# Attention on one core: the row maximum as the bias of sixteen exponents, in a new order of turns

## The chip, the cores and the metric

One core of a Trainium2 chip. TensorE (PE) multiplies matrices, VectorE (DVE), ScalarE (ACT) and GpSimd (POOL) work on tiles, SyncE (SP) issues transfers. Each engine takes its instructions in the order in which they were written and waits on semaphores. The metric is the device time of one execution in microseconds; the kernel before took 3493.25 us in the median of three runs (3489.05 to 3494.21).

## The reference

Input `x` is 32 batches of 64 tokens of 1024 columns. Two layers follow each other; the change is in the first half of the first one:

```python
w = weights[subjects]                              # one 64x64 matrix per batch, out of 32
x_m = einsum('bct,bcd->bdt', x, w)                 # mixes the 64 tokens of a batch
q, k, v = x_m @ Wq, x_m @ Wk, x_m @ Wv             # 32 heads of 32 for q, 8 for k and v
q, k = rope(q), rope(k)
scores = q @ k.T / sqrt(32), causal                # 64 x 64 for each batch and head
ctx = softmax(scores) @ v
x = x + ctx @ Wo
```

What follows is a mixture of experts with a gated dense layer, a SwiGLU with low-rank adapters, a sparse product, a long convolution and a second expert layer. None of that is touched.

## The kernel before

The kernel runs four stages in a row: `stage_attention`, `stage_moe`, `stage_swiglu`, `stage_tail`. In `stage_attention` the 2048 tokens are four groups of 512 (`NTB`), eight batches each (`GU`). The activations are kept transposed, with the channel on the partition, and in two parts, a high one rounded to `fp32r` and a low one with the rest; each weight chunk too. A product (`product`, L522) is one chunk of 128 output columns for 512 tokens: eight blocks of three matmuls, high by high, low by high, high by low, 24 in all. Per group there are

- 8 mixes (`mixing`, L506), whose results ACT copies as the high part (L349) and DVE subtracts for the low part (L442);
- 12 chunks `("qkv", gr, j)`: two of keys, two of values, eight of queries. DVE rotates keys and queries (`rope`, L428 to L433), ACT copies the values (L352), TensorE turns them (`turn_values`, L533) and ACT places them (`place_values`, L365);
- 8 output chunks `("wo", gr, j)`, added to the residual on DVE (L449).

For each of the 32 batches there is one softmax over a tile of 128 x 1024, that is 16 blocks of 64 columns for each partition: `scores` (L544), the causal mask added out of PSUM (L456), the maximum of each block (L459), its subtraction (L460), one exponent over the whole tile on ACT (L372), sum, reciprocal and division on DVE (L462 to L464), `turn` (L556: eight transposes), a copy by ACT (L378), `weighted` (L566), and the high and low part of the context (ACT L383, DVE L470). A batch's keys are laid out in blocks, one for each of four heads, in `kblk`; POOL makes them by a multiplication with a mask of zeros and ones (`block_keys`, L313).

The order is written out by hand (`attention_order`). A turn `u` has two lists of products and mixes that fill it; on TensorE it is: transposes of batch u-1, scores of batch u, first list, weighted values of batch u-1, second list. DVE runs the whole softmax of batch u at the start of its turn, then reads the lists' banks. The turns of the last group, 24 to 31, have one output chunk each; most others have two chunks.

Every chunk loads its weights (`load_w`, 512 KB) when the product three places before it has ended; ACT casts the high part (`high_w`, L343) and POOL subtracts for the low part (`low_w`, L305), both two chunks ahead. SP issues all transfers, with the mixing matrices of a group as eight loads at an address read from memory (`load_mix`, L256). Results of products lie in three PSUM banks in turn, so a product waits until the result three before it is read (`bank_free`).

Of the kernel before, what the change touches and what calls it, by code (L numbers as in the profile page):

```python
# [6 lines left out]
F32 = mybir.dt.float32  # L7
# [6 lines left out]
P = 128  # L14
# [27 lines left out]
for _name, _w in (("ident", P), ("flip", P), ("causal", SEQ), ("headblk", GRP), ("cos", SEQ), ("sin", SEQ),  # L42
                  ("iota8", E), ("rank8", E), ("iota64", CLUST), ("own2", 8), ("own4", 16), ("half", 4)):
    COLS[_name] = (_at, _at + _w)
    _at += _w
# [3 lines left out]
def constants():  # L49
# [11 lines left out]
    put("headblk", p[:, None] // HD == np.arange(GRP)[None, :])  # L61
# [55 lines left out]
def attention_order():  # L117

    start = [("mix", 0, f) for f in range(KC)]
    for j in range(12):
        start.append(("qkv", 0, j))
        if 4 <= j:
            start.append(("mix", 1, j - 4))
        if j in (5, 7):
            start.append(("v", 0, (j - 5) // 2))
    turns = []
    for gr in range(NTB):  # L130
        first, second = [[] for _ in range(KC)], [[] for _ in range(KC)]
        chunks = [("qkv", gr + 1, j) for j in range(12)] if gr + 1 < NTB else []
        out = [("wo", gr - 1, j) for j in range(KC)] if gr else []
        if gr == 0:
            first[0] = chunks[0:2]
            counts = (2, 2, 2, 1, 1, 1, 1)
            at = 2
        elif gr + 1 < NTB:
            mix = [("mix", gr + 1, f) for f in range(KC)]
            first[0] = mix[0:1]  # L140
            second[0] = mix[1:2]
            for j in range(3):
                second[0] += [out[j], mix[j + 2]]
            for j in range(3, 6):
                first[1] += [out[j], mix[j + 2]]
            first[1] += out[6:]
            second[1] = chunks[0:1]
            counts = (0, 2, 2, 2, 2, 2, 1)
            at = 1
        else:  # L150
            second[0] = out[0:1]
            for u in range(1, KC):
                first[u] = out[u:u + 1]
            counts, at = (), 0
        for u, n in enumerate(counts):
            first[u + 1] += chunks[at:at + min(n, 1)]
            second[u + 1] += chunks[at + 1:at + n]
            at += n
        assert at == len(chunks)
        for part in first, second:  # L160
            for u in range(KC):
                for j, half in ((5, 0), (7, 1)):
                    if ("qkv", gr + 1, j) in part[u]:
                        part[u].insert(part[u].index(("qkv", gr + 1, j)) + 1, ("v", gr + 1, half))
        turns += list(zip(first, second))
    return start, turns, [("wo", NTB - 1, j) for j in range(KC)]


def stage_attention(nc, g):
# [6 lines left out]
    with ctx:  # L176
# [3 lines left out]
        start, turns, end = attention_order()  # L180
# [12 lines left out]
        prob = sb("prob", [P, 2, 4 * GRP, SEQ])  # L193
        probT = sb("probT", [P, 2, 2, TB])
        top = sb("top", [P, 2, 4 * GRP])
        den = sb("den", [P, 2, 4 * GRP])
# [6 lines left out]
        const_in = sem("const_in"); id_in = sem("id_in"); x_in = [sem(f"x_in{k}") for k in range(2)]; mix_in = sem("mix_in")  # L203
# [3 lines left out]
        s_full = sem("s_full"); s_read = sem("s_read"); sub_done = sem("sub_done"); exp_done = sem("exp_done"); p_done = sem("p_done")  # L207
        t_full = sem("t_full"); t_out = sem("t_out"); pv_full = sem("pv_full"); ctx_hi = sem("ctx_hi"); ctx_lo = sem("ctx_lo"); x1_done = sem("x1_done")
        chain = sem("a_chain")
# [3 lines left out]
        order = list(start)  # L213
        for u, (a, b) in enumerate(turns):
            order += [("t", u - 1)] * (u > 0) + a + b
        order += [("t", BATCH - 1)] + end
# [28 lines left out]

        @block.sync
        def _(sp):
# [4 lines left out]
            def load_mix(gr):  # L252
                for b in range(GU):
                    h = b % 2
                    m = sp.value_load(mix_id[0:1, GU * gr + b:GU * gr + b + 1], min_val=0, max_val=31)
                    sp.dma_start(mix[h * SEQ:(h + 1) * SEQ, b // 2, h * SEQ:(h + 1) * SEQ],  # L256
                                 g["mix_w"][bass.ds(m, 1), :, :].rearrange("a c d -> (a c) d")).then_inc(mix_in, 16)

            def load_w(n):
                kind, gr, j = WEIGHT[n]  # L260
                sp.dma_start(wr[:, n % NW, :, :], g["attn_w"][j + (12 if kind == "wo" else 0)]).then_inc(w_in[n % NW], 16)
# [13 lines left out]
            load_mix(0)  # L275
# [3 lines left out]
            for i in range(NR):  # L279
                load_res(i)  # L280
            for n, w in enumerate(WEIGHT):
                sp.wait_ge(pj_full, BANK[w] + 1)
                if n + NW < len(WEIGHT):
                    load_w(n + NW)
                gr = {("qkv", 0, 0): 1, ("qkv", 1, 0): 2, ("qkv", 2, 0): 3}.get(w)
                if gr:
                    for half in range(2):
                        load_x(gr, half)
                    load_mix(gr)
# [12 lines left out]
        def _(pool):  # L302
            def low_w(n):
                pool.wait_ge(w_hi, n + 1)
                nc.gpsimd.tensor_tensor(wl[:, n % NW, :, :], wr[:, n % NW, :, :], wh[:, n % NW, :, :].bitcast(F32), ALU.subtract).then_inc(w_lo, 1)  # L305

            def block_keys(u):
                gr, b = u // GU, u % GU
                if u >= 3:
                    pool.wait_ge(s_full, 2 * (u - 2))  # L310
                for kc in range(2):
                    pool.wait_ge(rope_done, roped(gr, kc))
                    nc.gpsimd.tensor_tensor(kblk[:, u % 3, kc, :, :], kT[:, gr % 2, kc, None, b * SEQ:(b + 1) * SEQ].to_broadcast([P, GRP, SEQ]),  # L313
                                            cst(g, "headblk")[:, :, None].to_broadcast([P, GRP, SEQ]), ALU.mult).then_inc(k_blocked, 1)

            def follow(work):
                for w in work:
                    if w[0] in ("qkv", "wo") and WAT[w] + 2 < len(WEIGHT):
                        low_w(WAT[w] + 2)

            nc.gpsimd.memset(mix[:, :, :], 0.0).then_inc(mix_zero, 1)
            low_w(0)
            low_w(1)
            nc.gpsimd.memset(vblk[:, :, :, :, :], 0.0).then_inc(v_zero, 1)
            pool.wait_ge(const_in, 16)
            follow(start)
            block_keys(0)
            for u, (a, b) in enumerate(turns):
                if (u + 1) % GU:
                    block_keys(u + 1)  # L330
                follow(a)
                follow(b)
                if u + 1 < BATCH and (u + 1) % GU == 0:
                    block_keys(u + 1)
            follow(end)

        @block.scalar
        def _(act):
            def high_w(n):
                act.wait_ge(w_in[n % NW], 16 * (n // NW + 1))  # L340
# [14 lines left out]
            def place_values(w):  # L355
# [3 lines left out]
                if gr == 0:  # L359
                    act.wait_ge(v_zero, 1)  # L360
# [8 lines left out]

            def exponent(u):  # L370
                act.wait_ge(sub_done, u + 1)
# [2140 lines left out]
```

## Time and profile before

| | us |
|---|---|
| median of three runs | 3493.25 |
| the profiled execution | 3496.19 |
| its span, first to last instruction | 3494.6 |
| last product of the attention stage begins | 718.9 |
| first product of the attention stage begins | 28.1 |

Over the whole span TensorE is busy in 94%, DVE in 51%, ACT in 22%, POOL in 21%; the mean granted clock is 0.962 of 2.4 GHz. Times in the rows are counted from the start of the span. Matmuls overlap, so what an item costs on TensorE is read from its start to the start of the next one, not from its duration. In brackets stands how long an engine was idle before an instruction and what ended that.

### The profile page before, as it was taken

To read this page: it belongs to the slowest core of one execution; us is meant where nothing else is said; L and a number is where in the kernel's file an instruction comes from. 1 tells how busy PE (TensorE), PEld (TensorE's weight loads), DVE (VectorE), ACT (ScalarE), POOL (GpSimd) and SP (SyncE) were. 2 spreads that over 40 slices of the span, in tenths; PEclk is the share of its full clock that TensorE was granted. 3 is DMA by queue.
4 is the path that set the end of the run, shared out by engine and by line. 5 is a ranking of instruction groups with operands and counts; after the bars stand their busy time and mean duration, and the time that the engine had idled before them with its cause. 6 is when DMAs were issued, how large, how long until landed. Compare 5 with 4: busy or idle time off the path is not lost. (4 is left out here: it accounts for less than half of the span.)

```text
span 3494.6 us, 43238 instructions
## 1 busy us (share of the span) xinstructions
PE 3291.5 (94%) x16777; PEld 2783.9 (80%) x16777; DVE 1781.5 (51%) x2334; ACT 761.8 (22%) x1006; POOL 726.7 (21%) x484
## 2 busy tenths in 40 slices
PE   7989897879998899999999999999999789999999
PEld 6768785658887788888888788888888667889999
DVE  2766667513422455555555655555555494333222
ACT  2323232221100422222212421222221222320000
POOL 3423343204200311111112511111111362000000
PEclk9989998889999899999999799999999789999999
DMA  3314232267321522222223632222322323343332
GB/s 130 98 45 135 70 106 61 86 224 243 126 94 60 150 68 73 68 68 67 72 68 91 174 77 68 68 74 68 77 68 67 120 95 94 97 157 97 121 109 73
DMA packets 249767, 340.92 MB, mean 98 GB/s; under 512 B 71476, under 2 KB 168884, under 8 KB 247092
## 3 DMA queue, kind: packets, MB, share of 16 engines
q1 hardware_dynamic: 245524, 315.68, 30.9%
q0 software_dynamic: 4128, 23.60, 2.2%
q8 instruction: 85, 1.39, 0.2%
q14 instruction: 30, 0.25, 0.0%
HBM read 305.37 MB, written 57.44 MB: 104 GB/s over the span
## 5 line engine op out<-in xcount | busy, mean ns | idle before, releaser
L1417 DVE TENSOR_TENSOR swiglu_y_acc<-swiglu_y_acc,swiglu_d_ps 128x512 f32<-128x512 f32 x704 | 479.1, 686 | 571.9 <-PE swiglu_d_ps L1524 548.5
L1522 PE MATMUL swiglu_gu_ps<-swiglu_xh,swiglu_wts 128*128 128x512 f32 (+1 forms) x1504 | 572.4, 383 | 27.0 <-DVE swiglu_xl L1399 26.7
L1524 PE MATMUL swiglu_gu_ps<-swiglu_xh,swiglu_wts 128*128 128x512 f32 (+1 forms) x1504 | 566.4, 379 | 0.0
L1523 PE MATMUL swiglu_gu_ps<-swiglu_xl,swiglu_wts 128*128 128x512 f32 (+1 forms) x1504 | 566.2, 378 | 0.0
L1189 POOL TENSOR_TENSOR swiglu_wts<-swiglu_raws,swiglu_wts 32x1024 fp32r<-32x1024 f32 x88 | 216.7, 2463 | 1081.7 <-ACT swiglu_wts L1263 1081.7
L1522 PEld LDWEIGHTS swiglu_gu_ps<-swiglu_xh,swiglu_wts 128*128 128x128 f32 (+1 forms) x1504 | 279.8, 186 | 79.7 <-DVE swiglu_xl L1399 16.3
L1524 PEld LDWEIGHTS swiglu_gu_ps<-swiglu_xh,swiglu_wts 128*128 128x128 f32 (+1 forms) x1504 | 279.9, 186 | 57.5
L1523 PEld LDWEIGHTS swiglu_gu_ps<-swiglu_xl,swiglu_wts 128*128 128x128 f32 (+1 forms) x1504 | 280.3, 186 | 50.7 <-issue 0.2
L305 POOL TENSOR_TENSOR attn_wl<-attn_wr,attn_wh 128x1024 fp32r<-128x1024 f32 x80 | 194.4, 2433 | 458.8 <-ACT attn_wh L343 458.8
L1522 PE MATMUL swiglu_d_ps<-swiglu_ph,swiglu_wts 128*128 128x512 f32 x672 | 270.4, 402 | 7.1 <-DVE swiglu_y_acc L1417 7.1
L1524 PE MATMUL swiglu_d_ps<-swiglu_ph,swiglu_wts 128*128 128x512 f32 x672 | 263.3, 392 | 0.0
L1523 PE MATMUL swiglu_d_ps<-swiglu_pl,swiglu_wts 128*128 128x512 f32 x672 | 262.3, 390 | 0.0
L1303 ACT CAST swiglu_ph<-swiglu_prod 128x512 fp32r<-128x512 f32 x84 | 52.1, 621 | 668.4 <-DVE swiglu_prod L1422 668.4
L1389 DVE TENSOR_TENSOR swiglu_wts<-swiglu_raws,swiglu_wts 128x1024 fp32r<-128x1024 f32 x86 | 175.7, 2043 | 19.4 <-ACT swiglu_wts L1260 19.4
L1297 ACT ACTIVATE swiglu_silu<-swiglu_gu_ps 128x512 f32<-128x512 f32 x84 | 50.2, 597 | 488.0 <-PE swiglu_gu_ps L1524 488.0
L2343 PE MATMUL sparse_aux_ps<-sparse_x,conv_toep 128*128 128x256 f32 (+7 forms) x1024 | 152.2, 303 | 3.3 <-DVE sparse_x L2177 2.5
L2343 PEld LDWEIGHTS sparse_aux_ps<-sparse_x,conv_toep 128*128 128x128 f32 x1024 | 148.8, 191 | 7.4 <-DVE sparse_x L2177 2.9
L1522 PEld LDWEIGHTS swiglu_d_ps<-swiglu_ph,swiglu_wts 128*128 128x128 f32 x672 | 126.7, 189 | 31.2 <-DVE swiglu_y_acc L1417 9.2
L2298 PE MATMUL sparse_out_ps<-conv_yh,conv_wb 128*128 128x256 f32 x512 | 149.5, 292 | 0.0
L1524 PEld LDWEIGHTS swiglu_d_ps<-swiglu_ph,swiglu_wts 128*128 128x128 f32 x672 | 126.4, 188 | 28.0
L522 PE MATMUL attn_pj_ps<-attn_act1h,attn_wh 128*128 128x512 f32 x352 | 143.7, 408 | 1.5 <-issue 1.5
L2300 PE MATMUL sparse_out_ps<-conv_yh,conv_wb 128*128 128x256 f32 x512 | 144.7, 283 | 0.0
(372 smaller groups left out, 6333.0 us busy)
## 6 DMA issues: line engine op xcount, KB each, us to landing
swiglu_raws<-in_WguT SPq DMA_DIRECT2D x86, 512.0 KB, 4.0
attn_wr<-in_attn_w SPq DMA_DIRECT2D x80, 512.0 KB, 3.8
swiglu_raws<-own_lora_b SPq DMA_DIRECT2D x264, 128.0 KB, 4.0
conv_toep<-krev SPq DMA_DIRECT2D x32, 1024.0 KB, 5.6
swiglu_raws<-in_WdT SPq DMA_DIRECT2D x44, 512.0 KB, 3.7
moe_x<-own_x SPq DMA_DIRECT2D x8, 2048.0 KB, 12.1
own_lora_b<-in_lora POOLq DMA_DIRECT2D x32, 352.0 KB, 3.0
attn_x_tok<-in_x SPq DMA_DIRECT2D x8, 1024.0 KB, 6.8
```

The lines of the kernel that those rows point to most:

```text
L305: nc.gpsimd.tensor_tensor(wl[:, n % NW, :, :], wr[:, n % NW, :, :], wh[:, n % NW, :, :].bitcast(F32), ALU.subtract).then_inc(w_lo, 1)
L522: m = nc.tensor.matmul(pj_ps[:, n % 3, :], a, b[:, k, :], start=k + i == 0, stop=k == C - 1 and i == 2)
L1189: sub(w, raws[64:96, 2 + m, :], w.bitcast(F32), ALU.subtract).then_inc(b_lo, 1)
L1303: nc.scalar.copy(ph[:, n, :], prod[:, n, :]).then_inc(ph_done, 1)
L1389: tt(wts[:, 2 + m, :], raws[:, m, :], wts[:, m, :].bitcast(F32), ALU.subtract).then_inc(gu_lo, 1)
L1417: tt(y, y, d_ps[:, bank, :], ALU.add).then_inc(added, 1)
L1522: mm(out, wh, rh, start=start, stop=False)
L1523: mm(out, wh, rl, start=False, stop=False)
L1524: return mm(out, wl, rh, start=False, stop=stop)
L2298: mm(out, wh, rh, start=start, stop=False)
L2300: return mm(out, wl, rh, start=False, stop=stop)
L2343: ins = mm(aux_ps[:, m % 2, at + d * BATCH:at + W], toep[:, m % 2, h % 2, lo:lo + P], x3[:, 0:KC - d, u], start=d == 0, stop=d == KC - 1)
```

## The change

1. *Exponent.* The maximum of a block is scaled by -(32 ** -0.5) in a 128 x 16 instruction on DVE and enters 16 activations of 64 columns as the bias; the subtraction over the tile is gone. The softmax is in two parts, `shift` (mask, maximum, scaling) and `normalise` (sum, reciprocal, division), which stand at different places of the order. `prob`, `top`, `den` have three buffers.
2. *Order.* One list for all engines. A turn is: transposes of u-1, scores of u+1, weighted values of u-1, exponent of u+1, division of u, and then all fills.
3. *Keys.* ACT copies a batch's keys into the blocks (four copies of 32 partitions) into a tile that POOL has cleared once; these copies follow the exponent of the batch before.
4. *Weights.* Group 0 still casts and subtracts (12 + 8 chunks) and stores both parts to memory; the other 60 chunks load the two parts, 512 KB each.
5. *Mixing matrices.* For group 0 SP, ACT and POOL issue 3, 3 and 2 of the eight loads; for the later groups POOL issues all.

```diff
+    def turn(u, *fills):
+        work = [("t", u - 1), ("s", u + 1), ("pv", u - 1), ("e", u + 1), ("p", u)]
+        for f in fills:
+            work += f
+        return work
+
+    order = mix(0, 0, KC) + qkv(0, 0, 12)
+    order += [("s", 0), ("e", 0)] + qkv(1, 0, 1) + [("s", 1), ("e", 1), ("p", 0)] + qkv(1, 1, 2)
+    order += [("t", 0), ("s", 2), ("pv", 0), ("e", 2), ("p", 1)] + qkv(1, 2, 4)
+    for u in (2, 3, 4):
+        order += turn(u, qkv(1, 2 * u, 2 * u + 2))
+    order += turn(5, qkv(1, 10, 11)) + turn(6, qkv(1, 11, 12), mix(2, 0, 2)) + turn(7, mix(2, 2, 6))
+    for gr in (1, 2):
+        u = KC * gr
+        order += turn(u, mix(gr + 1, 6, KC), wo(gr - 1, 0, 3))
+        order += [("t", u), ("s", u + 2), ("e", u + 2), ("p", u + 1)] + wo(gr - 1, 3, KC) + [("pv", u)] + qkv(gr + 1, 0, 2)
+        for i in (2, 3, 4, 5):
+            order += turn(u + i, qkv(gr + 1, 2 * i - 2, 2 * i))
+        if gr == 1:
+            order += turn(u + 6, qkv(2, 10, 12), mix(3, 0, 2)) + turn(u + 7, mix(3, 2, 6))
         else:
+            order += turn(u + 6, qkv(3, 10, 11))
+            order += [("t", 22)] + qkv(3, 11, 12) + [("pv", 22), ("p", 23), ("t", 23), ("s", 24), ("pv", 23), ("e", 24), ("s", 25), ("e", 25), ("p", 24)]
+            order += wo(2, 0, 1)
+    for u in range(25, BATCH - 1):
+        order += turn(u, wo(2, u - 24, u - 23))
+    order += [("t", 30)] + wo(2, 7, 8) + [("pv", 30), ("p", 31), ("t", 31), ("pv", 31)] + wo(3, 0, KC)
+    return order
...
+        def fresh(n):
+
+            return WEIGHT[n][1] == 0
...
+            def store_w(n):
+                sp.wait_ge(w_lo, made(n))
+                sp.dma_start(g["dram"]["attn_wh"][place(n)].rearrange("p (k n) -> p k n", n=P), wh[:, n % NW, :, :].bitcast(F32)).then_inc(w_st[n % NW], 16)
+                sp.dma_start(g["dram"]["attn_wl"][place(n)].rearrange("p (k n) -> p k n", n=P), wl[:, n % NW, :, :].bitcast(F32)).then_inc(w_st[n % NW], 16)
...
             for n, w in enumerate(WEIGHT):
                 sp.wait_ge(pj_full, BANK[w] + 1)
+                if n + 1 < len(WEIGHT) and fresh(n + 1):
+                    store_w(n + 1)
+                if fresh(n):
+                    sp.wait_ge(w_st[n % NW], 32 * sum(fresh(m) for m in range(n % NW, n + 1, NW)))
                 if n + NW < len(WEIGHT):
                     load_w(n + NW)
...
+            for w in order:
+                if w in (("qkv", 0, 1), ("s", 1), ("s", 11)):
+                    gr = {("qkv", 0, 1): 1, ("s", 1): 2, ("s", 11): 3}[w]
+                    pool.wait_ge(pj_full, BANK["mix", gr - 1, C - 1] + 1)
+                    mix_in_place(pool, gr, range(GU), mix_in_p)
+                if w in WAT and WAT[w] + 2 < len(WEIGHT) and fresh(WAT[w] + 2):
+                    low_w(WAT[w] + 2)
...
+            def block_keys(u):
+                gr, b = u // GU, u % GU
+                act.wait_ge(rope_done, roped(gr, 1))
+                if u >= 3:
+                    act.wait_ge(s_full, 2 * (u - 2))
+                for i in range(GRP):
+                    rows = slice(HD * i, HD * i + HD)
+                    ins = nc.scalar.copy(kblk[rows, u % 3, :, i, :], kT[rows, gr % 2, :, b * SEQ:(b + 1) * SEQ])
+                ins.then_inc(k_blocked, 1)
+
             def exponent(u):
-                act.wait_ge(sub_done, u + 1)
-                nc.scalar.activation(prob[:, u % 2, :, :], prob[:, u % 2, :, :], ACT.Exp, scale=HD ** -0.5).then_inc(exp_done, 1)
+                act.wait_ge(top_done, u + 1)
+                for n in range(4 * GRP):
+                    ins = nc.scalar.activation(prob[:, u % 3, n, :], prob[:, u % 3, n, :], ACT.Exp, bias=top[:, u % 3, n:n + 1], scale=HD ** -0.5)
+                ins.then_inc(exp_done, 1)
...
-                link(nc.vector.tensor_reduce(top[:, u % 2, :], pr, AX, ALU.max))
-                tt(pr, pr, top[:, u % 2, :, None].to_broadcast([P, 4 * GRP, SEQ]), ALU.subtract).then_inc(sub_done, 1)
+                link(nc.vector.tensor_reduce(top[:, u % 3, :], pr, AX, ALU.max))
+                nc.vector.tensor_scalar(top[:, u % 3, :], top[:, u % 3, :], -(HD ** -0.5), None, ALU.mult).then_inc(top_done, 1)
+
+            def normalise(u):
+                pr = prob[:, u % 3, :, :]
                 dve.wait_ge(exp_done, u + 1)
```

`fresh(n)` is true for the chunks of group 0. On ACT the list is followed in the same order: `("t", u)` is the copy of the transposes, `("e", u)` the exponent of batch u and after it `block_keys(u + 1)`, `("pv", u)` the high context; on DVE `("s", u)` is `shift`, `("p", u)` `normalise`, `("pv", u)` the low context.

## Rows read from the trace of the kernel before

**Rows 1.** Windows: us, PE, PEld, DVE, ACT, POOL busy, PEclk, DMA share, GB/s

```profile
16.00:20.00 4.00, 4.00 (x19) 3.70 (x18) 0.00 (x0) 1.44 (x2) 1.44 (x1) 1.00 1.00 372
28.10:108.06 79.96, 76.46 (x369) 64.06 (x369) 29.43 (x56) 19.82 (x29) 29.14 (x14) 0.98 0.32 102
108.06:724.38 616.32, 544.89 (x2576) 437.49 (x2576) 402.52 (x424) 169.22 (x206) 218.24 (x129) 0.93 0.29 89
299.63:382.64 83.01, 83.01 (x410) 66.53 (x408) 72.02 (x81) 27.50 (x35) 33.47 (x21) 1.00 0.32 97
```

**Rows 2.** Waits of PE before 726 us: us in total, times, longest

```profile
PE attn_t_ps L556 <- DVE attn_prob L464: 44.5, 14, 6.3
PE attn_pj_ps L506 <- DMA attn_mix<-in_mix_w: 14.5, 1, 14.5
PE attn_pj_ps L522 <- DVE attn_act1l L442: 11.6, 2, 6.0
```

**Rows 3.** Timeline of PE, steady turns, item starts: start us, us

```profile
286.59 0.39 PE L522 MATMUL attn_pj_ps<-attn_act0h,attn_wh 128*128 128x512 f32 x1
...
292.12 1.08 PE L566 MATMUL attn_pv_ps<-attn_probT,attn_vblk 128*64 128x256 f32 x8
...
293.14 0.50 PE L522 MATMUL attn_pj_ps<-attn_act1h,attn_wh 128*128 128x512 f32 x1
...
298.76 1.03 PE L556 MATMUL attn_t_ps<-const,attn_prob 128*128 128x128 f32 x8
...
299.63 1.89 PE L544 MATMUL attn_s_ps<-attn_kblk,attn_q 128*128 128x256 f32 x8
...
301.17 0.59 PE L522 MATMUL attn_pj_ps<-attn_act1h,attn_wh 128*128 128x512 f32 x1
```

**Rows 4.** Timeline of PE, two transposes one turn apart in one-product turns

```profile
645.25 1.97 PE L556 MATMUL attn_t_ps<-const,attn_prob 128*128 128x128 f32 x8 [2.86 <-DVE attn_prob L464]
...
658.98 1.33 PE L556 MATMUL attn_t_ps<-const,attn_prob 128*128 128x128 f32 x5 [2.86 <-DVE attn_prob L464]
```

**Rows 5.** Timeline of POOL and DVE beside the first of them

```profile
641.77 2.34 POOL L305 TENSOR_TENSOR attn_wl<-attn_wr,attn_wh 128x1024 fp32r<-128x1024 f32 x1 [9.34 <-ACT attn_wh L343]
...
642.34 2.86 DVE L464 TENSOR_TENSOR attn_prob<-attn_prob,attn_den 128x1024 f32<-128x1024 f32 x1
...
649.66 1.23 DVE L456 TENSOR_TENSOR attn_prob<-attn_s_ps,const 128x1024 f32<-128x1024 f32 x1 [3.27 <-PE attn_s_ps L544]
```

**Rows 6.** Source view of L464: duration ns min/median/max, first and last start

```profile
L464 DVE TENSOR_TENSOR attn_prob<-attn_prob,attn_den x32: 1224/2896/3341, 117.3 to 669.8; 128x1024 f32<-128x1024 f32 x32
```

**Rows 7.** Groups by form, ACT and DVE: busy us, mean ns, idle before

```profile
L2097 ACT ACTIVATE sparse_x<-sparse_out_ps,sparse_bias 128x512 f32<-128x512 f32 x32 | 38.8, 1213 | 117.8 <-PE sparse_out_ps L2300 117.8
...
L1297 ACT ACTIVATE swiglu_silu<-swiglu_gu_ps 128x512 f32<-128x512 f32 x84 | 50.2, 597 | 488.0 <-PE swiglu_gu_ps L1524 488.0
...
L383 ACT CAST attn_act0h<-attn_pv_ps 128x512 fp32r<-128x512 f32 x24 | 14.0, 585 | 8.0 <-PE attn_pv_ps L566 7.8
...
L367 ACT COPY attn_vblk<-attn_t_ps 64x128 f32<-64x128 f32 x4 | 1.0, 260 | 0.0
...
L1713 ACT ACTIVATE sparse_dt<-sparse_dt 128x64 f32<-128x64 f32 x1 | 0.3, 256 | 5.1 <-DMA sparse_dt<-in_log_dt 5.1
...
L463 DVE RECIPROCAL attn_den<-attn_den 128x16 f32<-128x16 f32 x32 | 8.1, 253 | 1.1
```

**Rows 8.** Timeline, single rows of SP, ACT, PE and POOL

```profile
3.51 9.34 SPq L256 DMA_DIRECT2D attn_mix<-in_mix_w  x8
...
19.61 1.04 ACT L343 CAST attn_wh<-attn_wr 128x1024 fp32r<-128x1024 f32 x1 [1.12 <-DMA attn_wr<-in_attn_w]
...
20.56 1.07 ACT L349 CAST attn_act0h<-attn_pj_ps 128x512 fp32r<-128x512 f32 x2
...
171.56 1.06 PE L556 MATMUL attn_t_ps<-const,attn_prob 128*128 128x128 f32 x8 [1.41 <-ACT attn_vblk L367]
...
843.25 0.49 POOL L672 DMA_DIRECT2D own_lora_b<-in_lora  x1 [1.06 <-issue]
```

More of the change, by code:

```diff
@@ L117, in attention_order @@
 def attention_order():
[L122 to L149, printed above, removed]
-        else:
[L151 to L165, printed above, removed]
@@ L166, in attention_order, with mix, qkv, wo @@
-    return start, turns, [("wo", NTB - 1, j) for j in range(KC)]
+    def mix(gr, a, b):
+        return [("mix", gr, f) for f in range(a, b)] if gr < NTB else []
+    def qkv(gr, a, b):
+        work = []
+        for j in range(a, b):
+            work.append(("qkv", gr, j))
+            if gr == 0 and j >= 4:
+                work.append(("mix", 1, j - 4))
+            if j in (5, 7):
+                work.append(("v", gr, (j - 5) // 2))
+        return work
+    def wo(gr, a, b):
+        return [("wo", gr, j) for j in range(a, b)]
@@ L179, in stage_attention @@
         TT = TB // P
-        start, turns, end = attention_order()
+        order = attention_order()
         mix_id = sb("mix_id", [1, BATCH], I32)
@@ L471, in context_low @@
                    high[:, :, b * SEQ:(b + 1) * SEQ].bitcast(F32), ALU.subtract).then_inc(ctx_lo, 1)
[L473 removed]
+            for w in order:
                 if w == ("qkv", 0, 0):
                     dve.wait_ge(const_in, 16)
[L476 to L479 removed]
+                if w in BANK:
                     read_bank(w)
[L481 to L487 removed]
+                elif w[0] == "s":
+                    shift(w[1])
+                elif w[0] == "p":
+                    normalise(w[1])
+                elif w[0] == "pv":
+                    context_low(w[1])
         @block.tensor
@@ L568, in weighted @@
                 m.then_inc(pv_full, 1)
-            def work(items):
-                for w in items:
-                    {"mix": mixing, "qkv": product, "wo": product, "v": turn_values}[w[0]](w)
-            for w in start:
+            for w in order:
                 if w == ("v", 0, 0):
                     pe.wait_ge(const_in, 16)
-                work([w])
-            for u, (a, b) in enumerate(turns):
-                if u:
-                    turn(u - 1)
-                scores(u)
-                work(a)
-                if u:
-                    weighted(u - 1)
-                work(b)
-            turn(BATCH - 1)
-            weighted(BATCH - 1)
-            work(end)
+                if w[0] == "mix":
+                    mixing(w)
+                elif w in WAT:
+                    product(w)
+                elif w[0] == "v":
+                    turn_values(w)
+                elif w[0] == "s":
+                    scores(w[1])
+                elif w[0] == "t":
+                    turn(w[1])
+                elif w[0] == "pv":
+                    weighted(w[1])
 def stage_moe(nc, g):
```

170 lines of the change are left out of this document (76 added, 94 removed).

## The prediction

> **What bounds the kernel now.** I read the windows by stage first, then the waits of TensorE, then its timeline in turns of each kind. The change touches only the attention stage, which on TensorE ends at 724.4 us of a span of 3494.6. In the windows [rows 1] the reader is to see three stretches: the twelve products of the first group (28.10 to 108.06), everything behind the first scores (108.06 to 724.38: 616.3 us long, TensorE busy in 544.9 of them at a granted clock of 0.93), and a steady piece of that (299.63 to 382.64) in which TensorE is busy in all 83.01 us at clock 1.00. So the stage is TensorE-bound in places and loses 71 us of idle time and some slow clock in others. The waits [rows 2] say where: 44.5 us before the transposes of the probabilities, for the division L464 on DVE; 14.5 us at the start for the mixing matrices; 11.6 us for the low halves of the mixed activations.
>
> A steady turn shows what the work costs undisturbed [rows 3]: a product of 24 matmuls takes 5.53 (286.59 to 292.12), or 5.62 between two other kinds; the weighted values 1.02 (292.12 to 293.14), the transposes 0.87, the scores 1.54. A turn with two products and nothing late is about 14.8 us. A turn with one product is not limited by TensorE [rows 4]: it lasts 13.73 (645.25 to 658.98), ends in 2.86 of waiting for L464, and the transposes behind the wait last 1.97 instead of 1.03, since the clock falls to its lower level there.
>
> Why is L464 late? In that turn it runs from 642.34 to 645.20, exactly beside POOL's low halves (641.77 to 644.11) and block keys [rows 5]. Its duration is 1224 ns at least and 2896 in the median [rows 6], for one shape, so I price it at 1.22 where POOL has nothing to do (and at 2.9 in rival three). The Trainium skill (SBUF — State Buffer, "SBUF: two separate sides") states that a DVE instruction with two SBUF inputs and a GpSimd instruction that reads SBUF block each other for a whole instruction; the 1224 against 2896 agrees with that.
>
> **The change part by part.** Work on TensorE is the same; its order, what each turn waits for, and three other engines' loads differ.
>
> *Ideal work behind the first scores.* 68 products x 5.53 = 376.0; 32 x (0.87 + 1.54 + 1.02) = 109.8; 16 mixes and 6 turnings of values, taken at the price of the transposes (also eight matmuls of 128 columns), 22 x 0.87 = 19.1. Sum 504.9, against 616.3 now. Products now follow each other directly, so I take 5.53 and not 5.62.
>
> *One exponent.* 16 activations of 128x64 replace one of 128x1024. The nearest row is an exponential of the same shape, 256 ns [rows 7], without a column as bias. Below: ACT instructions overlap by 0.09 (19.61 plus 1.04 against a start at 20.56, [rows 8]), so 0.166 each, 2.7 in all. Above: the only activation with a bias column takes 1213 where one without takes 597 [rows 7]; the whole 616 on top gives 0.872, 14.0 in all. I take the nearest row without overlap: 16 x 0.256 = 4.1. DVE loses a subtraction of 1.22 and gains a 128x16 scaling, at the reciprocal's 0.253 [rows 7]. The Trainium skill (ScalarE: Activation LUTs, "What ACT_TABLE_LOAD costs") speaks against many small activations: a fixed 280 ns each with a bias pointer plus 0.833 per column, with some 93 overlapping. By that an estimate is 16 x 0.24 = 3.9, and the sum would be 2 us lower; no run yet shows the bias at this width.
>
> *The loops of a turn, new order* t(u-1), s(u+1), pv(u-1), then products. From the end of the scores: 0.39 until DVE starts (the last matmul's tail, 1.89 against 1.54 in [rows 3]); masking 1.22, maximum 1.22, scaling 0.25 with gaps, 2.76 together [rows 5, 7]. ACT loop: then exponent 4.1, keys of the next batch (4 copies at 0.26, [rows 7], 1.04), hand-overs 0.1, scores 1.54: 9.9 per turn. DVE loop: 0.39 + 2.76, low context at about ACT's 0.59 to 0.7 [rows 7], division part 1.22 + 0.25 + 1.22 with gaps 2.8, transposes and scores 2.4: 9.1. TensorE with one product: 0.87 + 1.54 + 1.02 + 5.62 = 9.05; with two, 14.5. So two-product turns are covered by TensorE on all sides, and one-product turns go at 9.9, set by ACT, in place of 13.7.
>
> *What is late next*, beyond the 504.9:
> - First turns: the scores of batch 1 wait for keys that stand behind exponent 0 on ACT (0.39 + 2.76 + 4.1 + 1.04 + 0.1 = 8.4 against a product of 5.6: 2.8), the scores of batch 2 likewise 1.5; rotation of the last query chunk 1.0; first transposes 0.45. 5.8.
> - Values are turned last in a turn and ACT must place them before the next transposes: 1.41 as at 171.56 [rows 8], now six times: 8.4.
> - Turn 5, one product: 0.9.
> - Two group borders: four mixes in a row, with ACT reading none before exponent and keys are done (2.4 + 0.39 + 2.76 + 4.1 + 1.04, then read 0.6 and low half 0.7, to 12.1 with hand-overs); the fourth mix, ready at 6.0, lacks a bank: 6.1; then the first output product waits 1.2 for the low context, 0.2 for a bank. 15.0.
> - Batches 22 to 26: the rotation, low context and division of batch 23 with TensorE idle 5.5; batch 25's scores 7.4 behind exponent 24 and its keys; 0.45; 1.5. 14.8.
> - Turns 26 to 30: five times 9.9 - 9.05: 4.5.
> - End: low context, division, transposes, copy, values, context of batch 31 in a row, TensorE idle 7.5.
> Sum 56.9. Six of these are long; a wait of 2.86 now costs the transposes 0.9 and the scores some 0.7 to 1.0 more [rows 4], so I take 2 us of slow clock for each: 12.
>
> *Weights.* 60 of 80 products load high and low halves (1 MB) in place of 512 KB, a cast on ACT and a subtraction on POOL; that frees POOL and 1.04 of ACT per product. One product later they are wanted, two products (11.1 us) after the issue, so 1 MB has time. For the 20 fresh ones SP also stores 1 MB; past the store stand load, cast (1.04) and low half (2.34). With 372 GB/s at full share [rows 1] 1.5 MB take 4.2, so about 10 of 11.1 us are used. In the eight fresh output products, 2 MB each with residuals, 5.6 of 5.53 us: no cover left. I charge 2 us there, bounds 0 and 20.
>
> *Start.* SP issues eight mixing matrices in 9.34 us [rows 8]; now SP, ACT and POOL share them, weights are issued 5.6 earlier, but behind the 2 MB of tokens. I let the second cast, at 19.61 now, start 4.2 earlier and the first product with it. For group 1 POOL issues eight more ahead of its fourth low half: 0.49 + 1.06 each [rows 8], 12.4 us, which makes the fourth product 1.1 late. From the first product to the first scores 79.96 pass now [rows 1] for work of 75.1 (12 x 5.53 + 10 x 0.87); I take 75.1 + 1.1 + 1.8 for stores = 78.0. Net 6.2 earlier at the first scores, bounds -4 and 9.
>
> *Sum.* 504.9 + 56.9 + 12 + 2 = 575.8 against 616.3: 40.5; with 6.2: 46.7. The profiled execution took 3496.19, 1.6 beyond its span and 2.9 above the median of 3493.25; 3496.2 - 46.7 = 3449.5, on the scale of the median 3446.6. **Forecast 3447 us.** Its own range is 3433 to 3463.
>
> **Rivals.**
> 1. *Activations overlap and the bias is free* (0.166). Every place above that stands behind an exponent gains 1.44: 13.8 together, and the loop becomes DVE's 9.1. 3433. For it: the overlap row. Against: no row has it with a bias column at 64 columns.
> 2. *Transfers hold back the fresh products.* The store of a fresh weight and the load behind it share the queues; there is no slack but 1 us. If stores cost 1.3 us more per product than I allow, 20 x 1.3 = 26, with slow clock 30: 3477. For it: only the eight output products lack cover by my own count. Against: 89 GB/s is today's mean [rows 1].
> 3. *POOL's absence does not free DVE.* The division stays 1.7 longer; turns go at 10.8, and it stands in the chain at four borders: 5 x 0.9 + 4 x 1.7 = 11: 3458.
> 4. *ACT becomes the bound of every turn; slower.* With 0.872 per exponent the ACT loop is 5.83 + 14.0 = 19.8, above the 14.5 of two products: 31 x 19.8, and 70 for the last batch and the eight last products (26 + 8 x 5.5), make 684 against 616.3; less 6.2: 3555. It is slower than now from 0.75 us per activation. For it: the 1213 row. Against: that row also writes a spread tile, which I cannot take apart.
>
> **How the numbers follow.** Forecast 0.55, rival one 0.17, two 0.15, three 0.08, four 0.05. Left out at the top are rival four and a part of rival two, at the bottom a part of rival one: range 3423 to 3483. What a measurement can tell from no change is 0.2%, 7 us. All but rival four, and a worse form of rival two, are faster by more: faster 0.93, same 0.02, slower 0.05.
>
> **What would show it.** The attention stage ends on TensorE near 678. The division (L464 now) lasts 1.22 to 1.3 nearly everywhere. The 16 exponents span about 4.1 us from first to last; turns 26 to 30 are 9.9 apart, with the scores waiting for the keys (ACT) and not the transposes for DVE. Two-product turns last 14.5 without idle TensorE. First product near 24, first scores near 102. Wrong would be: TensorE waiting for POOL or a DMA of the halves in the first group or the output products; two-product turns above 15; an exponent group above 6 us.

## The result, and the profile after

The changed kernel takes 3448.61 us in the median of four executions (3446.56 to 3449.69) beside 3493.73 for the kernel before: a ratio of 0.9868, 95% interval 0.9848 to 0.9887. The forecast was 3447, with 3423 to 3483 as its range. The profiled execution took 3449.69, with a span of 3448.0. The head of its page:

```profile
span 3448.0 us, 43732 instructions
PE 3275.7 (95%) x16777; PEld 2767.2 (80%) x16777; DVE 1680.0 (49%) x2334; ACT 830.2 (24%) x1554; POOL 537.7 (16%) x387
```

The windows view, of the stretch from the first scores to the end of attention and of the products of group 0 (same columns as [rows 1]):

```profile
102.17:683.21 581.04, 534.33 (x2578) 426.05 (x2576) 297.62 (x426) 239.09 (x752) 27.98 (x24) 0.96 0.48 161
22.52:102.17 79.65, 76.26 (x369) 64.11 (x369) 34.63 (x55) 18.14 (x30) 28.49 (x18) 0.98 0.73 259
```

Attention ends at 683.2 where it ended at 724.5. Behind the first scores the stretch is 581.0 long and not 616.3; TensorE idles 46.7 of it (71 before), and the clock there is 0.96 instead of 0.93 [rows 1]. VectorE's busy time falls from 402 to 298, GpSimd's from 218 to 28.

TensorE's waits in attention (us in total, times, longest), as [rows 2] before:

```profile
PE attn_s_ps L567 <- issue: 13.6, 10, 6.9
PE attn_pj_ps L526 <- DMA attn_mix<-in_mix_w: 11.5, 1, 11.5
PE attn_pj_ps L526 <- DVE attn_act1l L462: 10.6, 2, 5.3
PE attn_t_ps L580 <- DVE attn_prob L487: 9.1, 2, 5.0
PE attn_t_ps L580 <- ACT attn_vblk L376: 4.2, 3, 1.4
PE attn_t_ps L580 <- ACT attn_vblk L374: 4.1, 3, 1.4
PE attn_pj_ps L545 <- POOL attn_wl L328: 4.0, 2, 3.4
```

The 44.5 us for the division have become 9.1; it is L487 now. In its place stand waits of the scores that end on "issue" (13.6), waits of the mixes at the two group borders (10.6) and of the transposes for the placed values (8.3). One turn with one product, from TensorE's timeline (start, duration, [idle before]):

```profile
569.08 1.03 PE L580 MATMUL attn_t_ps<-const,attn_prob 128*128 128x128 f32 x8
570.45 1.96 PE L567 MATMUL attn_s_ps<-attn_kblk,attn_q 128*128 128x256 f32 x8 [0.33 <-issue]
572.35 1.08 PE L590 MATMUL attn_pv_ps<-attn_probT,attn_vblk 128*64 128x256 f32 x8
```

and ScalarE's timeline beside it:

```profile
570.38 1.01 ACT L399 COPY attn_probT<-attn_t_ps 128x1024 f32<-128x1024 f32 x1
573.48 0.59 ACT L404 CAST attn_act1h<-attn_pv_ps 128x512 fp32r<-128x512 f32 x1 [2.09 <-PE attn_pv_ps L590]
575.17 3.94 ACT L392 ACTIVATE attn_prob<-attn_prob,attn_top 128x64 f32<-128x64 f32 x16 [1.11 <-DVE attn_top L480]
579.02 1.20 ACT L386 COPY attn_kblk<-attn_kT 32x128 f32<-32x128 f32 x4
```

The next transposes start at 578.93, so the turn lasts 9.85 where it lasted 13.73 [rows 4]. The keys of the next batch end at 580.22, and the next scores start at 580.32 after 0.35 of idle: that "issue" wait is the wait for the keys, which stand behind the 16 exponents. The source view of the exponents (durations min/median/max):

```profile
L392 ACT ACTIVATE attn_prob<-attn_prob,attn_top x512: 331/333/350, 108.1 to 618.3; 128x64 f32<-128x64 f32 x171
```

333 ns each and 3.94 for sixteen means that one starts every 0.24. So of two readings in the prediction each was half right: an exponent lasts longer than the 256 of the row without a column [rows 7], and exponents do overlap, by about 0.09 [rows 8].

### The profile page after: what moved, and what is told of

The parts are those of the page before. It is cut to its first block and busy times, and to the rows that moved or that the text cites. A ratio compares the mean times of both kernels' runs of the same rounds, so it can differ in the third digit from the quotient of the medians.

```text
span 3448.0 us, 43732 instructions
## 1 busy us (share of the span) xinstructions
PE 3275.7 (95%) x16777; PEld 2767.2 (80%) x16777; DVE 1680.0 (49%) x2334; ACT 830.2 (24%) x1554; POOL 537.7 (16%) x387
## 3 DMA queue, kind: packets, MB, share of 16 engines
q8 instruction: 85, 1.39, 0.2%
## 5 line engine op out<-in xcount | busy, mean ns | idle before, releaser
L2319 PE MATMUL sparse_out_ps<-conv_yl,conv_wb 128*128 128x256 f32 x512 | 144.7, 283 | 0.0
L1543 PEld LDWEIGHTS swiglu_d_ps<-swiglu_pl,swiglu_wts 128*128 128x128 f32 x672 | 126.6, 188 | 22.0
```

What stands on the lines that cost most here:

```text
L1543: mm(out, wh, rl, start=False, stop=False)
L2319: mm(out, wh, rl, start=False, stop=False)
```

## The experiments

The change has three parts that the runs take apart: the exponents (its title) with the keys, the weights that are stored and loaded back, and the order. A fourth, the issuing of the mixing matrices by three engines, no run undoes by itself. Eight kernels follow, each timed against the kernel before (3494.41 beside the first four, 3493.84 beside the others). Where attention ends is told for each, as it moves less than the whole: the stages behind it, which no kernel here touches, took between 2764 and 2775 us in the ten profiled executions. Each kernel has one profile. Four kernels that are the same up to the first scores start these at 101.7, 102.2, 103.0 and 104.6, so small differences at the end of attention are read beside the stretch that begins with the first scores.

**The title undone.** The changed kernel with the subtraction on VectorE and one exponent:

```diff
-  for n in range(4 * GRP):
-      ins = nc.scalar.activation(prob[:, u % 3, n, :], ..., ACT.Exp, bias=top[:, u % 3, n:n + 1], ...)
+  nc.scalar.activation(prob[:, u % 3, :, :], ..., ACT.Exp, ...)
-  nc.vector.tensor_scalar(top[:, u % 3, :], top[:, u % 3, :], -(HD ** -0.5), None, ALU.mult)
+  tt(pr, pr, top[:, u % 3, :, None].to_broadcast([P, 4 * GRP, SEQ]), ALU.subtract)
```

> The changed kernel with its title undone and nothing else: VectorE subtracts the maximum over 128x1024 again and ScalarE takes one exponent of 128x1024. Theory (the 16 exponents are a cost that the new order absorbs, not the gain): ScalarE's part of a turn falls from 3.94 to about 1.06 us, VectorE's rises by about 1.2. The waits that end on keys behind an exponent shrink: those ahead of scores 1 and 2 (2.45 and 1.29) go, the two borders (5.29 each) and the wait ahead of scores 25 (6.87) shrink by about 2.9 each; the five one-product turns go from 9.87 to about 10.1, since the division ends later. Attention then ends about 11 us earlier than 683.2, at 670 to 676, and the kernel takes about 3438 (3433 to 3446). Rival (moving the subtraction off VectorE is what gained): the subtraction puts 1.2 us on VectorE in each of 32 turns and nothing comes back, attention ends at 690 to 720 and the kernel takes 3456 to 3485.

Measured: 3443.96 us (0.9856, 0.9841 to 0.9871), attention ends at 675.3. TensorE's waits:

```profile
PE attn_t_ps L578 <- DVE attn_prob L485: 14.5, 12, 5.0
PE attn_pj_ps L524 <- DVE attn_act1l L460: 7.6, 2, 3.8
PE attn_s_ps L565 <- issue: 5.7, 2, 5.1
```

The scores' waits fall from 13.6 to 5.7, the borders from 5.3 to 3.8 each; the division comes late by 0.4 in each one-product turn, which lasts 9.93. The borders gave 1.5 and not 2.9: the exponent is 2.9 shorter, but the subtraction of 1.22 is ahead of it. The theory holds: in this order the title's part costs attention 7.9 us (683.2 against 675.3), and 8.8 behind the first scores. The waits are the smaller part of these, as the division's grow from 9.1 to 14.5. The window from the first scores to the end of attention, beside 581.04 and 534.33 in the changed kernel:

```profile
103.01:675.26 572.25, 528.14 (x2578) 420.63 (x2576) 331.66 (x426) 147.22 (x272) 27.31 (x24) 0.98 0.47 164
```

TensorE idles 2.6 less, and is busy for 6.2 less at a clock of 0.98 and not 0.96. On the time itself the intervals of the two kernels overlap. The large gain is not from the title.

**Keys ahead of the exponents.** On ScalarE the copies of the keys of batch u+1 go first:

```diff
   elif w[0] == "e":
+      if w[1] + 1 < BATCH:
+          block_keys(w[1] + 1)
       exponent(w[1])
-  elif w[0] == "e" and w[1] + 1 < BATCH:
-      block_keys(w[1] + 1)
```

> The changed kernel with ScalarE copying the keys of batch u+1 ahead of the exponents of batch u instead of behind them. Theory (the waits marked issue ahead of scores are the key copies queued behind 16 exponents): the waits ahead of scores 1, 2, 25 (2.45, 1.29, 6.87) and of the one-product turns (0.33 to 0.35, 0.89) fall below 0.4 in all except that of scores 25, which stays at what VectorE's and ScalarE's softmax of 24 leaves; a one-product turn takes 9.5 to 9.6 where it took 9.87. Attention ends 11 to 15 us earlier, at 668 to 672, the kernel takes about 3436. Rival (the scores wait for the score banks that VectorE reads, not for keys): the waits stay and the time is within 3 us of 3448.6.

Measured: 3431.89 us (0.9828, 0.9812 to 0.9843), attention ends at 667.5.

```profile
PE attn_t_ps L580 <- DVE attn_prob L487: 9.9, 3, 5.0
PE attn_pj_ps L526 <- DVE attn_act1l L462: 8.1, 2, 4.1
PE attn_pj_ps L545 <- POOL attn_wl L328: 5.1, 1, 5.1
```

The scores' "issue" waits are down to one of 1.84; five one-product turns are 9.29 apart, which is TensorE's own work (0.87 + 1.82 + 1.01 + 5.58). So the keys were what the scores waited for, and TensorE is now the bound of the one-product turns; the turns in which values are turned still wait 1.35 to 1.41 for them to be placed.

**Weights cast anew.** All 80 chunks cast on ScalarE and subtracted on GpSimd, none stored; order, exponents and keys as in the change:

```diff
 def fresh(n):
-    return WEIGHT[n][1] == 0
+    return True
...
-store_w(0)
...
-    if n + 1 < len(WEIGHT) and fresh(n + 1):
-        store_w(n + 1)
...
```

> The changed kernel with its weights part undone: every one of the 80 weight chunks is loaded in 32 bits, cast on ScalarE (1.05 us) and subtracted on GpSimd (2.4 us) as before the change, nothing is stored or loaded back; the order and the exponents stay. Theory (the division was slow because GpSimd worked beside it): GpSimd's 60 more subtractions run beside VectorE, the division's median is back from 1.22 to between 2 and 3 us, and ScalarE carries 1.05 us more per product; one-product turns, at 9.87 with no slack on ScalarE, go to 10.5 to 12, two-product turns stay near 14.7; attention ends 8 to 25 us later, at 691 to 708, the kernel takes 3457 to 3474. Rival (order alone made the gain): division below 1.4, time within 5 us of 3448.6.

Measured: 3444.22 us (0.9857, 0.9842 to 0.9872), attention ends at 678.4. The theory falls, and with it a step of the prediction. The source view of the division, with GpSimd's 80 subtractions back:

```profile
L482 DVE TENSOR_TENSOR attn_prob<-attn_prob,attn_den x32: 1224/1225/1228, 115.2 to 624.1; 128x1024 f32<-128x1024 f32 x32
```

Not one of the 32 is slow. VectorE's and GpSimd's timelines in a one-product turn show why:

```profile
572.52 1.22 DVE L482 TENSOR_TENSOR attn_prob<-attn_prob,attn_den 128x1024 f32<-128x1024 f32 x1
```

```profile
576.70 2.37 POOL L323 TENSOR_TENSOR attn_wl<-attn_wr,attn_wh 128x1024 fp32r<-128x1024 f32 x1 [7.50 <-ACT attn_wh L347]
```

The division is over at 573.74, three us before the subtraction starts; before the change the two started within 0.6 us of each other [rows 5]. The new order, with the exponents as they are, does part them. ScalarE had room for the cast, too: in the changed kernel's turn above it waits 2.09 and 1.11, so its loop is a chain of waits and not full. One-product turns stay at 9.87.

**Exponents of 32 columns.** The same elements in 32 instructions a batch:

```diff
 for n in range(4 * GRP):
-    ins = nc.scalar.activation(prob[:, u % 3, n, :], ...)
+    for c in (slice(0, SEQ // 2), slice(SEQ // 2, SEQ)):
+        ins = nc.scalar.activation(prob[:, u % 3, n, c], ...)
```

> The changed kernel with each of the 16 exponents of 64 columns cut in two of 32 columns: the same elements, 32 instructions. Theory (an exponent's cost is mostly a fixed part, 64 columns add little): one takes about 0.306, the 32 follow each other at about 0.21 and span 6.5 to 7; ScalarE then needs about 11 to 12.5 us in a turn, so the one-product turns go from 9.87 to 12 to 13, the waits ahead of scores 1, 2 and 25 and at the borders grow by about 2.9 each; attention ends about 30 us later, at 705 to 722, the kernel takes 3470 to 3490. Rival (cost goes by columns): 32 exponents span about 4 us and the time is within 4 us of 3448.6.

Measured: 3510.43 us (1.005, 1.0037 to 1.0064), attention ends at 742.2: slower than before the change.

```profile
L393 ACT ACTIVATE attn_prob<-attn_prob,attn_top x1024: 304/307/323, 107.6 to 681.0; 128x32 f32<-128x32 f32 x171
```

```profile
PE attn_s_ps L568 <- issue: 40.7, 11, 9.8
PE attn_pj_ps L527 <- DVE attn_act1l L463: 16.2, 2, 8.3
PE attn_pj_ps L546 <- DVE attn_act1l L463: 6.1, 2, 3.1
```

An exponent of 32 columns takes 307 where one of 64 takes 333, and 32 of them span 6.91: half the columns take off 26 of 333 ns, so the fixed part is most of it. The theory's mechanism holds, its size does not: attention is 59 longer and not 30. The scores' waits go from 13.6 to 40.7, those of the borders from 10.6 to 22.3 with the products behind the mixes; in all TensorE's idle time grows by 42.1 (105.5 against 63.4), and the other 17 are slower work: the granted clock of the stage falls from 0.96 to 0.93, and in the one-product turns the scores last 2.7 to 2.9 where they lasted 1.90. Behind the wait ahead of 627.48 the granted clock is 0.62 over scores and weighted values (to 632.03); it is 1.00 over those of the changed kernel's turn above. An idle stretch was paid for once more in the clock behind it.

**The weights part alone**, on the kernel before: stores and loads of the halves as in the change, and nothing else of it (a cut of the edit).

```diff
 def load_w(n):
+    if fresh(n):
         sp.dma_start(wr[:, n % NW, :, :], ...)
+    else:
+        sp.dma_start(wh[:, n % NW, :, :].bitcast(F32), ...)
+        sp.dma_start(wl[:, n % NW, :, :].bitcast(F32), ...)
```

> The kernel before with the weights part alone: the halves of the 20 weight chunks of group 0 are stored and loaded back for groups 1 to 3, so 60 of 80 casts and 60 of 80 subtractions on GpSimd go; order, keys on GpSimd, VectorE's subtraction and the single exponent stay. In the casting run the new order alone had kept all 32 divisions at 1.22 us, none of them beside a GpSimd subtraction. Theory (in the old order it is GpSimd's weight subtraction beside the division that makes it 2.9, so taking it away would have done as well): the divisions of batches 8 on fall to 1.2 to 1.3, the 14 waits of 2.86 to 2.92 lose about 1.6 each with some slow clock behind them, the stores add 3 to 5 in group 0: attention ends at 690 to 702 (724.5 before) and the kernel takes about 3466 (3458 to 3474). Rival one (GpSimd's two key multiplications of 0.94 slow it as well): the division falls only to about 2 us, attention ends at 703 to 715, the kernel takes 3472 to 3486. Rival two (the order of TensorE's work makes the gain): division 2.9 or waits unchanged, 3490 to 3498.

Measured: 3461.73 us (0.9901, 0.9886 to 0.9916), attention ends at 691.0.

```profile
L494 DVE TENSOR_TENSOR attn_prob<-attn_prob,attn_den x32: 1224/1225/2905, 125.6 to 639.7; 128x1024 f32<-128x1024 f32 x32
```

Three of 32 divisions are still slow, and each has a subtraction of group 0's chunks beside it; the 29 others have none, but for 0.33 us in one, where the division, first to start, keeps its 1.22 and the subtraction takes 2.54. One of the three in the timeline of GpSimd and VectorE:

```profile
209.18 2.34 POOL L335 TENSOR_TENSOR attn_wl<-attn_wr,attn_wh 128x1024 fp32r<-128x1024 f32 x1 [25.99 <-ACT attn_wh L373]
209.74 2.85 DVE L494 TENSOR_TENSOR attn_prob<-attn_prob,attn_den 128x1024 f32<-128x1024 f32 x1
```

The division ends 1.07 after the subtraction does, nearly as if it had begun only then. In the kernel before, 30 of 32 divisions start behind such a subtraction and take 2.85 or more; the other two start ahead of one and take 1.22. The Trainium skill (SBUF — State Buffer, "SBUF: two separate sides") says that of such a pair the one that starts first holds the shared port pair for its whole instruction. All of these cases agree with it.

So one loss had two cures. From the first scores to the end of attention 616.5 us pass before the change and 581.0 after it; with the weights alone and with all the rest alone (the casting run) it is

```profile
115.92:691.02 575.10, 527.52 (x2578) 422.92 (x2576) 337.99 (x426) 113.33 (x148) 54.77 (x66) 0.97 0.48 163
96.81:678.41 581.60, 534.22 (x2578) 425.49 (x2576) 302.53 (x426) 298.77 (x810) 167.50 (x83) 0.96 0.31 95
```

The weights alone take off 41.4, the rest alone 34.9, and both together 35.4: neither adds to the other. The cures are not the same in the waits. With the weights alone TensorE still waits for the division, which is now short but late, by 1.2 in each one-product turn:

```profile
PE attn_t_ps L589 <- DVE attn_prob L494: 19.2, 13, 3.0
```

How much of the rest's 34.9 is the faster division, and how much the place that the order gives it, no run separates.

Ahead of the first scores TensorE's order is the same in all four kernels, and there the parts pull apart: the first scores start at 108.1 before, 115.9 with the weights alone, 96.8 with the rest alone and 102.2 with both. So the stores cost time there, 7.9 and 5.4. The 11.3 that the rest gains there must come in the main from the mixing matrices, whose issuing is what else it changes so early; that is argued, as no run undoes it by itself. At the end of attention it comes to 33.5 for the weights alone, 46.1 for the rest alone and 41.3 for both: on top of the new order the weights part costs.

**Four moves.** Keys ahead, and four things earlier or later in the order:

```diff
-  gr = {("qkv", 0, 0): 1, ...}.get(w)                 # tokens of group 1
+  gr = {("qkv", 0, 1): 1, ...}.get(w)
-  if j in (5, 7):                                     # values turned
+  if j in ((4, 6) if gr else (5, 7)):
-  turn(7, mix(2, 2, 6))                               # both borders
+  [("t", 6), ("s", 8), ("pv", 6)] + m[:1] + [("p", 7)] + m[1:] + [("e", 8)]
-  [("t", 22)] + qkv(3, 11, 12) + [("pv", 22), ("p", 23), ("t", 23), ...
+  [("t", 22), ("p", 23)] + qkv(3, 11, 12) + [("pv", 22), ("t", 23), ...    # and 30, 31
```

> The keys copied ahead of the exponents, and four moves in the order: the tokens of group 1 are asked for one product later, the values are turned one product earlier in groups 1 to 3, the first mix and the softmax's second half stand ahead of the exponents at the two group borders, and the second half of batches 23 and 31 stands directly behind the transposes before it. Theory (each wait ends on a thing queued late and can be taken out by its place alone): from 667.5, the wait of 5.13 in the first group with the slow product behind it goes (8), the six waits of 1.35 to 1.41 go (8), the borders lose 2 to 4 each, batches 23 and 31 about 4 each: attention ends at 634 to 645, the kernel takes about 3403 (3397 to 3412). Rival (some of these waits are of transfers or of the engine's work and only move): attention ends at 650 to 667, 3416 to 3432.

Measured: 3409.39 us (0.9749, 0.9736 to 0.9762), attention ends at 634.7.

```profile
PE attn_pv_ps L593 <- ACT attn_probT L402: 5.8, 3, 2.4
PE attn_t_ps L583 <- DVE attn_prob L490: 3.7, 3, 1.5
PE attn_pj_ps L548 <- POOL attn_wl L331: 2.5, 1, 2.5
```

The waits for the placed values and for the division of batches 23 and 31 are gone. At the borders the wait of 4.06 became two, of 1.39 and 2.42 at the first and 1.52 and 2.29 at the second, on other things. From the first mix to the first output product the second border takes 19.1 (22.3 with the keys ahead alone), which is the 2 to 4 expected, but the first 24.7 (24.1). Another move failed as well: with the tokens asked for later, the wait for a low half did not go, it went from the fifth product to the sixth (2.54).

**The same without the title**, with the subtraction and the single exponent put back as in the first experiment:

> The same kernel as the run with the four moves, with the title undone: VectorE subtracts, ScalarE takes one exponent of 128x1024. Theory (with the keys ahead, the 16 exponents no longer stand before anything that TensorE waits for, and the subtraction on VectorE does): one-product turns go at 9.9 where the 16 exponents let them go at 9.3, so 0.6 over six turns, and some 1.2 at batches 23 and 31; against this the borders gain up to 2.9 each. It comes out 0 to 8 us slower than the run with the four moves. Rival (as in the order of the changed kernel, the subtraction is the better form): 4 to 8 us faster than it.

Measured: 3410.56 us (0.9763, 0.9749 to 0.9776), attention ends at 637.6. With the keys ahead the sixteen exponents are the better form in attention by 2.9 us (by 3.5 behind the first scores, 534.9 against 538.3); on the time the intervals overlap.

**The same without the stores**: the moves but that of the tokens, every chunk cast anew.

> The four moves, except that the tokens keep their place, and the weights cast anew for all 80 chunks, with no stores and loads of halves. Theory (the stores are what makes the fifth product wait, and the order keeps GpSimd's subtractions off the division): no wait on the low half in the first group, divisions at 1.22; ScalarE carries 1.05 more in a product, which its 9.3 in a one-product turn has little room for; it comes within 4 us of the run with the four moves. Rival (more work on ScalarE and GpSimd than the order can cover once the turns are shorter): divisions above 1.5 in places or one-product turns above 9.9, 5 to 20 us slower.

Measured: 3402.84 us (0.9745, 0.9732 to 0.9758), attention ends at 634.5. The window from its first scores to the end of attention:

```profile
96.97:634.46 537.49, 518.43 (x2578) 415.46 (x2576) 328.01 (x426) 295.42 (x810) 166.42 (x83) 0.99 0.33 102
```

No product of group 0 waits for a low half, and the clock is 0.99. One thing was expected and missed: not every division is kept free.

```profile
L485 DVE TENSOR_TENSOR attn_prob<-attn_prob,attn_den x32: 1224/1225/2335, 112.4 to 580.8; 128x1024 f32<-128x1024 f32 x32
```

Two of the 32, those of batches 23 and 31, which the moves put earlier, start behind a subtraction of GpSimd again and take 1.91 and 2.33. So the order parts the two engines by its places, and a move can bring them together again. This kernel beats the one before and the changed one, and does so without the weights part; the kernel with stores and the four moves is not told apart from it.

## Why the prediction was right, and where it was not

*What held.* The exponents: 16 in 4.1 forecast, 3.94 measured, one every 0.24; rivals one (0.166) and four (0.872) fall by that row. The Trainium skill (ScalarE: Activation LUTs, "What ACT_TABLE_LOAD costs") has 280 ns plus 0.833 a column for an activation with a bias pointer; an estimate from it is 333 for 64 columns and 307 for 32. Both are the medians measured here. One-product turns: 9.9, measured 9.85 to 9.88, with the scores waiting for the keys as told. Division 1.22 to 1.3: 1.225 in all 32. Rival three falls by the run with the weights alone, where GpSimd's absence does free 29 of 32. First scores: 102, measured 102.17, though the first product came 1.4 earlier than forecast (22.5) and the way from there to the scores took 1.6 longer (79.6). The waits behind the first scores came to 46.7 and not 56.9:

| wait | forecast | measured |
|---|---|---|
| first turns | 5.8 | 1.05 + 2.45 + 1.29 |
| placed values, six | 8.4 | 8.3 |
| turn 5 | 0.9 | 0.33 |
| the two borders | 15.0 | 2 x 5.3, and 1.0 |
| batches 22 to 26 | 14.8 | 4.98 + 6.87 + 0.89 |
| turns 26 to 30 | 4.5 | 5 x 0.33 to 0.35 |
| end | 7.5 | 4.08 + 1.10 + 1.46 |
| output products (priced apart, at 2) | - | 0.61, at the sixth |

*The term that was too small: TensorE's own work.* 504.9 plus 12 of slow clock was forecast, 534.3 measured, 17 more. The scores were priced at 1.54, from a turn in which a product follows them [rows 3]. In the new order the weighted values follow 27 of the 32, and the scores' share is then 1.82 (21 of them in the last experiment). The products came out as priced: 5.58 to 5.60 behind the weighted values, 5.45 behind a product. A two-product turn lasts 14.75 (290.32 to 305.07) and not 14.5. The difference is not new work. In the kernel before, it stood in the product behind the scores, which takes 5.77: it starts at 301.17 [rows 3], and the next item at

```profile
306.94 1.08 PE L566 MATMUL attn_pv_ps<-attn_probT,attn_vblk 128*64 128x256 f32 x8
```

The prediction read that turn as 14.8, and then added up the new one from the scores at their shortest and a product from another place. How much of the 17 is work and how much clock: the last experiment, with the same instructions at clock 0.99, is busy for 518.4. So the work was about 13 too low, and the slow clock about 16 where 12 were allowed. Of the 13, 8.8 are the scores': without their waits they take 58.1 there, where 32 x 1.54 was priced.

*The wrong cause at the start.* The fourth product was to be 1.1 late, for GpSimd's eight issues of the mixing matrices. It was not late; the fifth was, by 3.38. In the casting run, where nothing is stored, those eight issues stand as in the change and no product of group 0 waits, so the issues are not the cause. The stores are. The windows from 24 to 48 us, with stores and without (the last two columns are the transfers' share and GB/s):

```profile
24.00:48.00 24.00, 20.62 (x92) 16.77 (x90) 5.20 (x10) 2.70 (x4) 10.04 (x11) 1.00 0.79 291
24.00:48.00 24.00, 24.00 (x108) 19.85 (x107) 5.79 (x10) 4.53 (x8) 12.28 (x12) 1.00 0.52 181
```

The load for the fifth product is issued at 34.58 and cast at 44.34 with stores, at 33.62 and 39.55 without. With the tokens moved the wait remained, so the stores are necessary and the tokens' place is not enough. From the first product to the first scores the stores cost 5.3 (79.64 against 74.38), where 1.8 was allowed. This is rival two's mechanism, and TensorE waiting for GpSimd in the first group is a sign that the prediction had named as wrong; its size was 3.4 of waiting and a product of 7.2 behind it, not 26. The 0.61 at the sixth output product is not the stores': in the casting run the same product waits 0.60.

Nor was a wait at the fifth product new. The kernel before has one of 2.91 with nothing stored, which the prediction did not name; there SyncE is held by the eight issues, and the load for this product stands behind them:

```profile
35.96 9.65 SPq L256 DMA_DIRECT2D attn_mix<-in_mix_w  x8
45.66 1.06 SPq L261 DMA_DIRECT2D attn_wr<-in_attn_w  x2
53.04 0.47 PE L522 MATMUL attn_pj_ps<-attn_act0h,attn_wh 128*128 128x512 f32 x1 [2.91 <-POOL attn_wl L305]
```

The change moves these issues to GpSimd, and the stores put as much back.

*The wrong reason for the division.* The prediction read rightly that GpSimd's subtraction beside the division makes it 2.9, and concluded that it is the weights part that frees it. The casting run shows that the rest of the change does it without the weights part. The number came out the same, as both are in the change. A forecast for the weights part alone from this reasoning came true (attention's end at 690 to 702, measured 691.0); one for the rest without it erred, as the expectation of the casting run did.

*What is luck.* Attention was to end near 678 and ended at 683.2, 5 late. The untouched stages took 2764.8 where they had taken 2770.1, 5 shorter, which no one forecast. Within attention, too, errors cancelled: behind the first scores TensorE's work and slow clock were 17 too low, the waits 11 too high and the term for the output products 1.4 too high, which leaves 5 of 581.0. Part of that is one error on both sides: a one-product turn was forecast as 9.05 of work and 0.85 of waiting, and is 9.52 and 0.35. So the 1.6 between forecast and median says nothing of the sum's accuracy. The spread is not the change's: five executions of the kernel with four moves took 3402.55, 3402.91, 3409.39, 3410.60 and 3410.95. What makes it was not looked for.

## What to carry to other kernels

When an instruction is slow beside another engine's, first ask whether a different order would part them; here the order did for the division all that storing the halves and loading them back did, without the transfers, though two divisions collided again when a later order moved them. When one wide ScalarE instruction becomes sixteen, look at what is queued behind it on that engine: moving four key copies ahead of the exponents was worth more than the choice between bias and subtraction. And price a whole turn in the surroundings that its steps will have: here what the scores seemed to save ahead of a product stood in that product.

## What the runs showed of the hardware

- A VectorE division over 128 x 1024 that starts 0.56 behind a GpSimd subtraction takes 2.85 and ends 1.07 after it; where the division starts first, it takes 1.22 and the subtraction 2.54 in place of 2.34.
- Halving an exponent's columns from 64 to 32 takes it only from 333 to 307 ns, one every 0.24 and 0.21 us.
- A copy of 32 partitions x 128 elements takes 292 ns on ScalarE.
- From start to next start eight score matmuls take 1.54 when a product follows them and 1.82 when the 64-column weighted values do; the product behind them takes 5.64 to 5.77, one behind a product 5.45.
- 42 us of added idle time in the 32-column run came with 17 us of slower work: with a wait of 2.5 ahead of them in a turn the scores took 2.7 to 2.9, without it 1.90.
